# Expert weights split once into high and low parts and kept in DRAM

## What was changed

The split of the expert weights moves into the first layer's two feed-forward stages. The weights are laid out as 170 pieces of 128x256 (five for each of 34 experts), two pieces beside tile 0 of a pair and one beside tile 1. Each is loaded, rounded on ScalarE, subtracted on VectorE, and both parts are stored in DRAM by a DMA that ScalarE issues. In the expert stages SyncE loads high and low part of a piece together, 256 KB, into the tile that TensorE reads; the splits there are gone, and so are the raw buffers. The order of ScalarE's and VectorE's work in a turn is another.

```diff
@@ feed_forward @@
+        ex_raw = [ctx.enter_context(nc.sbuf_tensor(f"ex_raw{i}_{tag}", [P, z, PIECE], F32)) for i, z in enumerate(SPLIT_SIZES)]
+        ex_split = [ctx.enter_context(nc.sbuf_tensor(f"ex_split{i}_{tag}", [P, z, 2, PIECE], F32R))
+                    for i, z in enumerate(SPLIT_SIZES)]
+        ex_in, ex_high_done, ex_low_done, ex_stored = (sems(name) for name in
+                                                       ("ex_in", "ex_high_done", "ex_low_done", "ex_stored"))
...
+                            sp.wait_ge(ex_low_done[b], n)
+                            sp.dma_start(ex_raw[b][:], expert_raw[b][n - 1]).then_inc(ex_in[b], 16)
...
+                def expert_high(n, b):
+                    act.wait_ge(ex_in[b], 16 * n)
+                    act.wait_ge(ex_stored[b], 16 * n)
+                    nc.scalar.activation(ex_split[b][:, :, 0], ex_raw[b][:], ACT.Copy).then_inc(ex_high_done[b], 1)
+
+                def expert_store(n, b):
+                    act.wait_ge(ex_low_done[b], n + 1)
+                    act.dma_start(expert_split[b][n - 1], ex_split[b][:].bitcast(F32)).then_inc(ex_stored[b], 16)
+
                 with act.Fori(0, NCH) as c:
                     first, last = begin(c)
                     for b in range(2):
                         gu_high_part(first, b)
                     with act.Fori(0, pairs - 1) as h:
                         for b in range(2):
+                            expert_high(first + h, b)
                             values(first + h, b)
                             gu_high_part(first + h + 1, b)
+                            expert_store(first + h, b)
                     for b in range(2):
+                        expert_high(last, b)
                         values(last, b)
+                        expert_store(last, b)
+                for b in range(2):
+                    act.wait_ge(ex_stored[b], 16 * (NCH * (run + 1) * pairs + 1))
...
-                        product(first + h, 0)
-                        product(first + h, 1)
+                        for b in range(2):
+                            dve.wait_ge(ex_high_done[b], first + h + 1)
+                            nc.vector.tensor_tensor(ex_split[b][:, :, 1], ex_raw[b][:], ex_split[b][:, :, 0].bitcast(F32),
+                                                    ALU.subtract).then_inc(ex_low_done[b], 1)
+                            product(first + h, b)
@@ experts, sync @@
-                        slot, landed = sp.snap(parity, min_val=0, max_val=1), None if alone else sp.snap(16 * before)
-                        for j in range(3):
-                            if not alone:
-                                sp.wait_ge(gu_split[j], n)
-                            sp.dma_start(gu_raw[j][:], w_gu[e, j]).then_inc(gu_in[j], 16)
+                        slot = sp.snap(parity, min_val=0, max_val=1)
+
+                        def piece(i, to, landed, freed):
+                            sp.wait_ge(freed, n)
+                            sp.dma_start(to.bitcast(F32), w_split[e, i]).then_inc(landed, 16)
+
+                        for j in range(2):
+                            piece(j, gu[j][:].rearrange("p i k z -> p i (k z)"), gu_in[j], gu_done[j])
                         if not alone:
-                            sp.wait_ge(w_in, landed)
+                            sp.wait_ge(w_in, 16 * before)
                             sp.wait_ge(weighted[1], n)
                         sp.dma_start(w_all[:, bass.ds(slot, 1)], w_rows[bass.ds(e, 1), c].to_broadcast([P, CH]).unsqueeze(1)
                                      ).then_inc(w_in, 16)
-                        if not alone:
-                            sp.wait_ge(dn_in, landed)
-                            sp.wait_ge(dn_split, n)
-                        sp.dma_start(dn_raw[:, bass.ds(slot, 1)], w_dn[bass.ds(e, 1)].rearrange("e p k h -> p e k h")
-                                     ).then_inc(dn_in, 16)
+                        piece(3, dn[0][:], dn_in[0], down_done[0])
+                        piece(2, gu[2][:].rearrange("p i k z -> p i (k z)"), gu_in[2], gu_done[2])
+                        piece(4, dn[1][:], dn_in[1], down_done[1])
@@ experts, gpsimd and tensor @@
-                    pool.wait_ge(dn_high_done, n + 1)
-                    pool.wait_ge(weighted[1], n + 2)
-                    nc.gpsimd.tensor_tensor(dn_low[:].unsqueeze(1), dn_raw[:, bass.ds(n & 1, 1)],
-                                            dn_high[:].bitcast(F32).unsqueeze(1), ALU.subtract).then_inc(dn_split, 1)
...
-                        pe.wait_ge(gu_split[j], n + 1)
+                        pe.wait_ge(gu_in[j], 16 * n)
                         pe.wait_ge(freed, n)
                         for kt in range(KT):
-                            w, w_low = gu_high[j][:, kt, 0:m], gu_low[j][:, kt, 0:m]
+                            w, w_low = gu[j][:, 0, kt, 0:m], gu[j][:, 1, kt, 0:m]
...
-                    pe.wait_ge(dn_split, n + 2)
+                    pe.wait_ge(dn_in[0], 16 * n)
                     pe.wait_ge(h_split[0], n + 1)
...
                 def down_tail(n, final=False):
+                    pe.wait_ge(dn_in[1], 16 * n)
                     pe.wait_ge(h_split[1], n + 1)
@@ experts, scalar and vector @@
-                def turn(n, more):
-                    gates(n, 0)
-                    if more:
-                        gu_high_part(n + 1, 0)
-                        gu_high_part(n + 1, 1)
-                    gates(n, 1)
-                    if more:
-                        gu_high_part(n + 1, 2)
-                    h_high_part(n, 0)
-                    act.wait_ge(dn_in, 16 * n)
-                    act.wait_ge(down_done[1], n)
-                    nc.scalar.activation(dn_high[:].unsqueeze(1), dn_raw[:, bass.ds(n & 1, 1)], ACT.Copy
-                                         ).then_inc(dn_high_done, 1)
-                    h_high_part(n, 1)
-
                 first, last = first_of(act, 0), last_of(act, NCH - 1)
                 act.wait_ge(cleared, 1 + run)
-                for j in range(3):
-                    gu_high_part(first, j)
-                with act.Fori(first, last) as n:
-                    turn(n, True)
-                turn(last, False)
+                with act.Fori(first, last + 1) as n:
+                    gates(n, 0)
+                    h_high_part(n, 0)
+                    gates(n, 1)
+                    h_high_part(n, 1)
...
-                def turn(n, more=True, added=None):
-                    if more:
-                        gu_low_part(n + 1, 0)
-                        gu_low_part(n + 1, 1)
+                def turn(n, added=None):
                     product(n, 0)
-                    if more:
-                        gu_low_part(n + 1, 2)
-                    product(n, 1)
                     if added:
                         add_chunk(*added)
                     h_low_part(n, 0)
+                    product(n, 1)
                     h_low_part(n, 1)
```

More of the change, by code:

```diff
@@ L37 @@
 HALF, TAIL = P // 2, MI - P
+PIECE, PIECES = 256, 5
+SPLIT_STEPS = 2 * NCH * (T0 // 2)
+SPLIT_SIZES = (2, 1)
 PAIRS_AT, FIRST_AT = (SHARED // MI + NE) * NCH, (SHARED // MI + NE) * NCH + NCH
@@ L360, in _, with feed_forward @@
                         low_part(pool, c)
-def feed_forward(nc, k, tag, rows, w_gu, w_dn, func):
+def feed_forward(nc, k, tag, rows, w_gu, w_dn, func, expert_raw, expert_split):
     kind, pairs = "fp4", T0 // 2
@@ L398, in _ @@
             def _(sp):
+                k.prime(sp, ex_high_done, ex_low_done)
+                k.prime(sp, ex_stored, by=16)
                 k.prime(sp, gu_high_done, gu_split, dn_high_done, dn_split, gu_done, acted_done, prod_done,
@@ L527, in _, with experts @@
                     add.then_inc(y_added, 1)
-def experts(nc, k, tag, w_gu, w_dn, w_rows):
+def experts(nc, k, tag, w_split, w_rows):
     run = k.again("moe")
@@ L545, in experts @@
         sb = lambda name, shape, dt=F32: ctx.enter_context(nc.sbuf_tensor(f"{name}_{tag}", shape, dt))
[L546 to L549, removed]
+        gu = [sb(f"gu{j}", [P, 2, KT, P], F32R) for j in range(3)]
+        dn = [sb(f"dn{i}", [P, 2, HID], F32R) for i in range(2)]
         w_all = sb("w_all", [P, 2, CH])
@@ L557, in experts @@
         three, two = lambda name: k.sems(f"{name}_moe", 3), lambda name: k.sems(f"{name}_moe", 2)
-        gu_in, gu_high_done, gu_split, gu_done = three("gu_in"), three("gu_high_done"), three("gu_split"), three("gu_done")
-        w_in, dn_in, dn_high_done, dn_split = sem("w_in"), sem("dn_in"), sem("dn_high_done"), sem("dn_split")
+        gu_in, gu_done, w_in, dn_in = three("gu_in"), three("gu_done"), sem("w_in"), two("dn_in")
         acted_done, weighted, prod_done = two("acted_done"), two("weighted"), two("prod_done")
@@ L567, in _ @@
             def _(sp):
[L568 to L571, removed]
+                k.prime(sp, gu_done, acted_done, prod_done, h_high_done, h_split, down_done, y_added)
+                k.prime(sp, weighted, by=2)
```

(40 more changed lines are left out.)

## What the kernel has to compute

```python
combine = zeros((T, E)).at[arange(T)[:, None], topk_idx].add(topk_w)   # E = 32 experts, 6 for a token
g = jnp.einsum('th,ehm->etm', xf, gate_w)                              # h = 256, m = 176
u = jnp.einsum('th,ehm->etm', xf, up_w)
eo = jnp.einsum('etm,emh->eth', jax.nn.silu(g) * u, down_w)
...
```

## Baseline

| | |
|---|---|
| median of three runs | 3288.45 us |
| the profiled execution, its own time | 3281.14 us |
| its span in the profile | 3279.3 us |
| TensorE busy (matmul) | 2751.8 us, 84% |
| VectorE busy | 2139.0 us, 65% |
| ScalarE busy | 2008.4 us, 61% |
| GpSimd busy | 1164.8 us, 36% |
| mean granted TensorE clock | 0.956 |
| TensorE busy from 300 to 400 us (first feed-forward) | 97.11 us |
| TensorE busy from 2900 to 3000 us (second expert stage) | 88.15 us |
| VectorE busy from 2900 to 3000 us | 83.50 us |

### Its profile

How to read it: one execution, slowest core, us unless ns; L and a number is a source line. 1 busy time by engine, 2 the same in 40 slices (tenths; PEclk the granted TensorE clock), 3 DMA queues, 4 the chain that set the end, 5 groups by cost and what they waited for, 6 DMA issues and landing times. The chain is left out here.

```text
span 3279.3 us, 51583 instructions
## 1 busy us (share of the span) xinstructions
PE 2751.8 (84%) x13056; PEld 2165.7 (66%) x13056; DVE 2139.0 (65%) x2937; ACT 2008.4 (61%) x3911; POOL 1164.8 (36%) x977
## 2 busy tenths in 40 slices
PE   0599979889887999488888879989899894888887
PEld 0477757777775777266666657768687672666665
DVE  9433358678673333588888747657475665888887
ACT  2366647667674665277777556666666552777775
POOL 5344412222233444155555331211313111555554
PEclk9899989999998999699999989999999996999999
DMA  5133211011011332144433220111112000434333
GB/s 161 56 92 92 86 34 37 27 32 34 26 35 56 91 91 69 30 120 123 123 119 121 74 69 26 52 38 35 54 32 63 27 22 27 123 119 122 121 122 113
DMA packets 177671, 237.40 MB, mean 72 GB/s; under 512 B 21405, under 2 KB 111645, under 8 KB 177181
## 3 DMA queue, kind: packets, MB, share of 16 engines
q1 hardware_dynamic: 175456, 230.64, 23.6%
q10 hardware_dynamic: 2176, 6.29, 0.5%
HBM read 227.91 MB, written 8.95 MB: 72 GB/s over the span
## 5 line engine op out<-in xcount | busy, mean ns | idle before, releaser
L615 POOL TENSOR_TENSOR acted_f<-acted_f,w_all_f 128x512 f32<-128x512 f32 x254 | 329.1, 1295 | 527.6 <-ACT acted_f L698 303.8
L735 DVE TENSOR_TENSOR gu_low_f<-gu_raw_f,gu_high_f 128x256 fp32r<-128x256 f32 x381 | 384.6, 1034 | 160.4 <-ACT gu_high_f L689 158.7
L1152 POOL TENSOR_TENSOR wi_low_a<-w_in_a,wi_high_a 128x256 fp32r<-128x256 f32 (+1 forms) x98 | 101.7, 1038 | 525.3 <-ACT wi_high_a L1391 525.3
L1422 ACT ACTIVATE probs_a<-probs_a,minus_peak_a 128x256 f32<-128x256 f32 (+1 forms) x512 | 239.2, 470 | 26.7 <-DVE minus_peak_a L1568 26.7
L1152 POOL TENSOR_TENSOR wo_low_a<-w_out_a,wo_high_a 128x256 fp32r<-128x256 f32 x128 | 120.7, 943 | 352.8 <-ACT wo_high_a L1396 352.8
L512 DVE TENSOR_TENSOR prod_f<-acted_f,banks 128x512 f32<-128x512 f32 x128 | 88.0, 688 | 227.7 <-ACT acted_f L491 227.7
L649 PE MATMUL bank<-h_high_f,dn_high_f 128*128 128x512 f32 x254 | 110.4, 435 | 119.4 <-DVE h_low_f L750 119.4
L640 PE MATMUL banks<-xn_low_f,gu_high_f 128*128 128x512 f32 x508 | 199.2, 392 | 0.0
L639 PE MATMUL banks<-xn_high_f,gu_high_f 128*128 128x512 f32 x508 | 198.9, 392 | 0.0
L641 PE MATMUL banks<-xn_high_f,gu_low_f 128*128 128x512 f32 x508 | 198.4, 391 | 0.0
L417 POOL TENSOR_TENSOR gu_low_f<-gu_raw_f,gu_high_f 128x512 fp32r<-128x512 f32 x128 | 171.7, 1343 | 73.2 <-ACT gu_high_f L481 73.2
(11 more groups left out here) (292 smaller groups left out, 8839.1 us busy)
## 6 DMA issues: line engine op xcount, KB each, us to landing
gu_raw_f<-in_ffn_gu SPq DMA_DIRECT2D x381, 128.0 KB, 2.0
gu_raw_f<-ffn_weights SPq DMA_DIRECT2D x128, 256.0 KB, 2.6
w_all_f<-combine_rows SPq DMA_DIRECT2D x127, 256.0 KB, 3.6
dn_raw_f<-in_ffn_down SPq DMA_DIRECT2D x127, 256.0 KB, 3.5
dn_raw_f<-ffn_weights SPq DMA_DIRECT2D x128, 128.0 KB, 2.0
w_out_a<-in_attn_o SPq DMA_DIRECT2D x128, 128.0 KB, 2.1
w_qk_a<-in_attn_qk SPq DMA_DIRECT2D x64, 256.0 KB, 2.6
w_in_a<-in_attn_q SPq DMA_DIRECT2D x66, 128.0 KB, 2.0
```

Of the source, the lines that this page charges most:

```text
L615: nc.gpsimd.tensor_tensor(acted[i][z].unsqueeze(1), acted[i][z].unsqueeze(1), w_all[z, bass.ds(n & 1, 1)], ALU.mult).then_inc(weighted[i], 1)
L735: nc.vector.tensor_tensor(gu_low[j][:], gu_raw[j][:], gu_high[j][:].bitcast(F32), ALU.subtract).then_inc(gu_split[j], 1)
L1152: nc.gpsimd.tensor_tensor(low, raw, high.bitcast(F32), ALU.subtract).then_inc(done, 1)
L1422: last = nc.scalar.activation(row, row, ACT.Exp, bias=minus_peak[b][:, i, s:s + 1], accum_out=total[b][:, i, s:s + 1])
```

## A guess before measuring

The prediction took TensorE's waits for late loads in the expert stages to bound the kernel: 3288 + 860 (stalls) + 140 (low clock) + 20 (first layer), about 4310 us; it predicted 4300 us, range 3980 to 4700.

## Measured

New time over old: 1.4555, so slower.

| | before | after |
|---|---|---|
| median | 3291.16 us (3282.54 to 3296.06, 4 runs) | 4783.91 us (4778.5 to 4809.42, 4 runs) |
| ratio to before | | 1.4555, 95% interval 1.4493 to 1.4617 |
| profiled execution, its own time | 3281.14 us | 4786.02 us |
| its span | 3279.3 us | 4784.4 us |
| mean granted TensorE clock | 0.956 | 0.823 |

Every engine but TensorE had less to do, and the kernel took 1493 us more. A stage is taken here from the start of its first matmul to the end of its last. The two kinds of stage gained 1378.0 + 130.0 = 1508.0 us in the profiled runs, whose spans differ by 1505.1 us, so the rest of the kernel took as long as before, within 3 us.

The account below looks back on a forecast made before the run.

Parts of the forecast that it names:

- The main cause: Expert stages: SyncE's single load order makes TensorE stand still for a whole load twice in a turn.
- The stalls: Expert stages: 3.6 us and 4.1 us, 7.7 us in a turn in place of 0.94, times 127, +860 us.
- the allowance for the low clock: Expert stages: TensorE restarts at the low clock in part of the turns, 1.1 us a turn, +140 us.
- The price in the first layer's stages: First layer's feed-forward: TensorE the limit; ScalarE's copies, issues and perhaps a table load add +20 us over 64 pairs.
- The chain on the other engines: Expert stages: ScalarE, GpSimd and VectorE, now in series, stay shorter than the 15 us turn and add nothing.
- strongest way to the other side: Expert stages: loads run ahead, chain fits under matmuls, 119 us come back, about 3190 us; chance of faster 0.04.

## Afterwards

### Why the prediction was right in its direction and too low in its size

The prediction had the kernel slower, at 4300 us with a range of 3980 to 4700; it took 4783.91 us, outside the range.

**The main cause was named rightly.** The prediction had TensorE wait for a whole load twice in a turn, and it does. The change gives each ready piece of weights one buffer and has SyncE issue the loads in one order: the first down piece, which must wait for the down product of the turn before, ahead of gate and up piece 2, which TensorE wants right after that product (these matmuls are tile 2); and in the same way the tail's down piece ahead of piece 0 of the next turn (tile 0). So TensorE stands still for a whole load twice in a turn. With the same bytes and buffers, and the loads only issued in the order in which the buffers come free, the kernel took 3547.25 us in place of 4783.91, and its expert stages 1102.8 us in place of 2350.2. So the order of the loads, by its stalls and by the low clock after them, is the measured cause of 1247 of the 1508 us that the expert stages and the first layer's stages gained together.

**The stalls were sized well.** 3.6 + 4.1 = 7.7 us in a turn were forecast in place of 0.94, +860 us. The trace of the kernel after has 442 us before tile 2 and 587 us before tile 0, which is 3.5 and 4.6 us in a turn, and 1018 us of time without matmuls in the two stages in place of 119, +899 us. The second is longer than forecast because SyncE takes 1.7 us and more across the end of its loop, between the issue that it was waiting for and the one that TensorE wants.

**The step that failed is the allowance for the low clock.** The prediction put 1.1 us a turn on it, +140 us, by taking it that only part of the turns would restart at 1.2 GHz. The clock was 0.70 on average over both expert stages, and the same matmuls were busy 479 us longer, 3.8 us a turn. Not all of it need be the clock: in the kernel with its loads issued in order, with the matmuls in short groups but the clock at 0.99, they were busy 66 us longer than before. That leaves 413 us for the low clock, and filling the stalls, told below, gave 430 us back: three times what was allowed. In a turn of the kernel after, read in its timeline from 2100.75 to 2114 us, both stalls are followed by matmuls 0.43 us apart, where they are 0.23 us apart at the high clock; after the second stall, of 3.56 us, the first two steps are 0.33 and 0.34 us and nearly all others slow. When 14 matmuls that nobody reads were put in each stall, the clock went back to 0.99, the expert stages were 430 us shorter, and the kernel, with 3556 matmuls more, took 4364.73 us. A row of the kernel before had shown the price already: at the start of the first expert stage, after TensorE had stood still for 7.70 us, the low clock lasted 4 us, and a turn has only 6.4 us of matmuls, split in two groups by the stalls. In the same turn of the kernel after the clock came back 3 us into the first group (2100.75 to 2103.76), and it was lost again in the second. The Trainium skill describes this under "TensorE: Matmul & The Clock Gate", section "HAM oscillation — how this bites in real kernels": a loop whose groups of matmuls are shorter than its waits for a DMA begins group after group at the low clock. The trace agrees in part: the gate and up matmuls that follow a stall have a median duration of 628 or 632 ns where they had 389 or 395 before, but the head's first down matmuls, later in their group, have 393 ns; and the second group of that turn began at the high clock and fell.

**The price in the first layer's stages was too small as well.** +20 us were allowed, +130.0 us were measured (552.7 to 682.7 us). The prediction had taken TensorE for the limit there, busy 97 us in 100. It was so no longer: its waits for the low part of the gate and up weights, which come through ScalarE and GpSimd, grew from 35 to 134 us. ScalarE got two copies a pair and also a second table load. In its loop the first operation is now a copy, and the timeline of the kernel after shows a table load ahead of the copy and another ahead of the Gelu:

```profile
246.77 1.28 ACT L511 ACT_TABLE_LOAD   x1 [0.25 <-issue]
248.07 0.64 ACT L511 ACTIVATE ex_split_f<-ex_raw_f 128x512 fp32r<-128x512 f32 x1
248.72 1.28 ACT L503 ACT_TABLE_LOAD   x1
...
250.01 0.60 ACT L503 ACTIVATE acted_f<-bank 128x512 f32<-128x512 f32 x1
```

The Trainium skill says under "ScalarE: Activation LUTs", section "Table sets: the hidden batching unit", that cheap functions such as the copy are in every set. By that a second load would not be needed for the copy's sake; this trace has 56 of them, one in each pass of the loop. But they are not the main price: with the copy behind the Gelu, so that they were gone, the stages took 669.6 us; with the expert piece's load moved ahead of the down tile's, 644.7 us; with both, 628.6 us. The other 76 us are not explained by an experiment.

**The chain on the other engines was rightly seen as hidden, and it hides a loss.** The prediction put the serial chain through ScalarE, GpSimd and VectorE below the stalled turn. With the stalls taken away it comes out: 8.61 us from one head gate to the next on ScalarE, where a whole turn took 7.7 us before. So the prediction's strongest way to the other side, 3190 us with the wait before the down product given back, was not to be had by a better order of loads alone: that kernel took 3547.25 us, 1.0784 of before (1.0757 to 1.081).

The sum as it came out, in the profiled runs: time without matmuls +899, longer matmuls +479 (the low clock for the most part), first layer's stages +130, together 1508 us, against 860 + 140 + 20.

### What to carry to other kernels

Where one queue issues all loads, write down the order in which the consumer frees the buffers and issue in that order: one load that waits for a late event holds back every load behind it, however early its own buffer was free. When stalls like these (3.5 and 4.6 us) come back in every turn, charge the matmuls that follow them at the low clock, not in part of the turns but in most. Work taken off busy engines gives nothing back until the wait that ends last has been found for the new order, and the new order on the relieved engine (here gate, copy, gate, copy on ScalarE, 8.61 us a turn) can be longer than the old one was.

### What the runs showed of the hardware that was not expected

- Added matmuls made a kernel faster: 3556 of them, which nobody reads, took the granted clock of the expert stages from 0.70 to 0.99 and the kernel from 4783.91 to 4364.73 us.
- The low clock can arrive after a stall is over: at 2109.98 us, after 3.56 us of standing still, the second matmul starts 0.33 us after the first, the next 0.34 us after that, and only then are they 0.43 us apart. The granted clock was 1.00 over the first of these distances and 0.50 from 2110.65 on.
- Two table loads with only a copy between them took 1.28 us each, with 0.25 us of issue ahead of the first and none ahead of the second; yet 56 fewer of them shortened the two stages by 13 us only.
